# State-space scan: the LayerNorm means and the projection moved ahead of one sum over states on TensorE

## The diff under test

In TensorE's order of a chunk, the extra group of bank P stood at the end of step 13 and that of bank Q at the end of step 14. Both now stand at step 12, in front of the sum of state 10 (which belongs to step 12). The spread of the next chunk's first B row, at step 13, is therefore behind both groups. Nothing else changes on any engine.

```diff
-        CONV_PE, XPROJ_PE, D_PE, OUT_PE, DT_PE, Z_PE, EP_PE, EQ_PE = 0, 3, 3, 4, 6, 11, 13, 14
+        CONV_PE, XPROJ_PE, D_PE, OUT_PE, DT_PE, Z_PE, EP_PE, EQ_PE = 0, 3, 3, 4, 6, 11, 12, 12
...
                     if s == D_PE:
                         skip_term(g, ch % 2)
+                    if s == EP_PE:
+                        extra_P(i, ch, first, last)
+                    if s == EQ_PE:
+                        extra_Q(i, ch, first, last)
                     for back, t in TOTAL[s]:
                         if before or not back:
                             total(g - back, t)
...
                     if after and s == Z_PE:
                         gate(i, ch + 1)
-                    if s == EP_PE:
-                        extra_P(i, ch, first, last)
-                    if s == EQ_PE:
-                        extra_Q(i, ch, first, last)
```

## The program it belongs to

```python
xn = layer_norm(xf, norm_g, norm_b)              # over 512 channels
chunks = ...                                     # 4 groups of 128 channels
def step(h, inp):                                # 16 states, 256 inner channels
    dt_t, B_t, C_t, x_t = inp
    h = exp(dt_t * A) * h + (dt_t * x_t) * B_t
    y = einsum('bds,bs->bd', h, C_t)
...
y = (y + xc * D_param) * silu(z)
ym = y @ out_proj_w.T + skip_scale * chunks
y = layer_norm(ym, norm_g, norm_b)
y = y @ proj_w.T + proj_b
```

## Baseline

| what | value |
|---|---|
| median of 3 | 11097.92 us |
| profiled execution | 11097.78 us, span 11095.9 us |
| busy: PE, DVE, ACT, POOL | 82%, 85%, 60%, 71% |
| 4000 to 6000 us: DVE, POOL, PE, ACT busy | 1835.76, 1740.30, 1614.69, 1397.02 us of 2000 |
| granted TensorE clock in that stretch | 0.93 |

### Its profile

The page is one execution under the profiler, slowest core; times in us unless marked ns, Lnnn a source line. Parts: engine busy times, 40 slices in busy tenths (PEclk is TensorE's granted clock), DMA queues, the critical chain, the costliest instruction groups (busy, mean ns, idle before and its releaser), DMA issues. The chain is left out here.

```text
span 11095.9 us, 127558 instructions
## 1 busy us (share of the span) xinstructions
PE 9116.8 (82%) x28836; PEld 3740.9 (34%) x28836; DVE 9470.1 (85%) x9166; ACT 6678.8 (60%) x10154; POOL 7874.2 (71%) x4310
## 2 busy tenths in 40 slices
PE   3788887887888878788888887878868999999997
PEld 1222222222222222222222222222225655655654
DVE  5999999999999999999999999999975777777775
ACT  3777667676767776766767677676743333333332
POOL 2988888888888888888888888888862333333332
PEclk9899899999999999999999999999988999999998
DMA  5333333333333333343333333334331011011010
GB/s 173 88 95 91 102 90 95 104 95 100 91 92 97 90 100 92 91 107 93 101 92 90 99 90 98 95 93 105 91 92 26 25 28 29 25 29 29 25 29 20
DMA packets 531592, 885.88 MB, mean 80 GB/s; under 512 B 79736, under 2 KB 218144, under 8 KB 528544
## 3 DMA queue, kind: packets, MB, share of 16 engines
q1 hardware_dynamic: 530720, 876.36, 30.0%
HBM read 528.99 MB, written 75.50 MB: 54 GB/s over the span
## 5 line engine op out<-in xcount | busy, mean ns | idle before, releaser
L966 POOL TENSOR_TENSOR hc<-h,cq 128x1024 f32<-128x1024 f32 x2048 | 4793.3, 2359 | 735.8 <-DVE h L822 581.6
L713 ACT ACTIVATE dA<-dt,A 128x512 f32<-128x512 f32 x4096 | 2777.5, 687 | 2348.1 <-DVE h L822 2324.1
L822 DVE TENSOR_TENSOR_SCAN h<-dA,state,dbx 128x512 f32<-128x512 f32 x3200 | 3892.0, 1266 | 217.4 <-ACT dA L713 198.8
L571 PE MATMUL yp<-hc,both 128*64 128x512 f32 x8192 | 2234.3, 649 | 1199.0 <-POOL hc L966 1198.3
L805 DVE TENSOR_TENSOR dbx<-u,bB 128x1024 f32<-128x1024 f32 x1600 | 1950.6, 1219 | 126.5 <-issue 34.7
L571 PEld LDWEIGHTS yp<-hc,both 128*64 128x64 f32 x8192 | 471.8, 141 | 2744.9 <-POOL hc L966 1930.6
L561 PE MATMUL bB<-dbc,sel 128*128 128x512 f32 x2048 | 1244.1, 692 | 76.0 <-DVE dbx L805 75.9
L956 POOL TENSOR_TENSOR dbp<-u,bq 128x1024 f32<-128x1024 f32 x448 | 1054.8, 2354 | 270.2 <-DMA bq<-cd 207.6
L822 DVE TENSOR_TENSOR_SCAN h<-dA,state,dbp 128x512 f32<-128x512 f32 x896 | 1098.7, 1268 | 13.1 <-POOL dbp L956 13.0
L1917 POOL TENSOR_TENSOR a_X<-a_X,a_qn 128x512 f32<-128x512 f32 x128 | 208.1, 1657 | 879.8 <-PE a_bc L1291 758.5
L1927 POOL TENSOR_TENSOR a_half<-a_l 128x256 f32<-128x256 f32 x256 | 187.9, 734 | 863.0 <-DVE a_l L1788 863.0
(11 more groups left out here) (244 smaller groups left out, 14199.5 us busy)
## 6 DMA issues: line engine op xcount, KB each, us to landing
cq<-cd SPq DMA_DIRECT2D x1024, 256.0 KB, 3.9
dt<-dt SPq DMA_DIRECT2D x1024, 128.0 KB, 2.3
u<-u SPq DMA_DIRECT2D x1024, 128.0 KB, 2.3
bq<-cd SPq DMA_DIRECT2D x896, 128.0 KB, 3.6
xs<-in_x_dram SPq DMA_DIRECT2D x16, 2048.0 KB, 7.8
xn<-in_x_dram SPq DMA_DIRECT2D x32, 1024.0 KB, 5.3
xr<-in_x_dram SPq DMA_DIRECT2D x32, 1024.0 KB, 5.3
x<-xr SPq DMA_DIRECT2D x32, 1024.0 KB, 5.0
```

Of the source, the lines that this page charges most:

```text
L571: ins = mm(yp[m * HALF:(m + 1) * HALF, s % 2, :], k["both"][:, :], hc[s % HR][:, m, :], start=False, stop=(s >= NS - 2))
L713: A(dA[:, m, :], dt2[q][:, s % 2, m, :], ACT.Exp, scale=k["A"][:, s % 2 * NM + m, s // 2:s // 2 + 1]).then_inc(dA_ready, 1)
L822: nc.vector.tensor_tensor_scan(h[s % HR][:, m, :], dA[:, m, :], src[:, m, :], start, ALU.mult, ALU.add).then_inc(scan_done, 1)
L966: tt(hc[s % HR][:, :, :], h[s % HR][:, :, :], cq[part % 2][:, kk % CPAIRS, :].unsqueeze(1).broadcast_to([P, NM, T]), ALU.mult).then_inc(hc ...
```

## Expected

VectorE was taken to bound the scan stage. Waits removed against the new wait for the spread gave +7 us per four chunks, +220 us in all; somewhat less was taken: 11280 us, 8 in 10 between 11130 and 11390.

## Timing with the edit

Run time went up by 1.7%.

The change makes the kernel slower: 11289.69 us median of 4 runs (11275.99 to 11293.98) against 11097.11 us (11092.65 to 11100.88) for the kernel before, a ratio of 1.0172 with a 95% interval of 1.016 to 1.0184. The work is the same (127558 instructions in both); what changed is who waits for whom.

A forecast was written before the change was run, and what follows sets the result against it.

The forecast's parts named there:

- The waits that the change removes: VectorE at a chunk's end: waits for the extra groups should go, 3.79 us plus about 0.9 at the first bank.
- The wait that it makes: VectorE's product before a chunk's last scan waits for the spread B row: 3.2 us at full clock, 5.3 at half clock.
- The half clock: TensorE idles some 3.6 us before the first group; some five matmuls at half clock add 2.1 us a chunk.
- The forecast's other side: TensorE's clock stays full, each chunk 2.1 us better, kernel ends at about 11045 us; chance of faster 0.14.
- The forecast's own sum: Chunk kinds of the scan stage: about 0.6, +3.7, +1.5 and +1.2 us lost; +7 per four chunks, times 32: +220 us.

The follow-up runs named there:

- the four trial kernels: Changed kernel with: spread ahead of both groups, 10829.53 us; groups behind state 10's sum, 11050.75; gate's bank Q matmul issued four times, 11438.49; idle stretch filled with zeros, 11112.79.

## Looking back

### Why the prediction was right

The kernel went from 11097.11 to 11289.69 us; 11280 us had been forecast, within 11130 to 11390. **The main cause:** the two early groups hold back the spread of the next chunk's first B row, and VectorE, the busiest engine, waits for that before it can go on to the last scan of the chunk: 554.5 us in 124 waits, where it was 27.5 us before. With the spread alone put ahead of the groups the kernel took 10829.53 us, and that wait was 17.0 us.

**The waits that the change removes.** It was forecast that VectorE would no longer wait for the means and the projection. Right: 319.3 us of such waits became 36.1, and all of these lie behind the last chunk, at the end of the stage, where the kernel before has 37.2 us of them. Within the chunks 282.2 us became nothing. The forecast had both groups move by two steps; the one in bank P moves by one only, which changes nothing in the sum.

**The wait that it makes.** Forecast: 3.2 us a chunk at full clock and 5.3 with five of eight matmuls at half clock, since TensorE does both groups and two sums first. Right in kind and a little too large: a chunk whose first group ran at full clock (3.70 us) had a wait of 2.81 us, one with a first group of 5.40 us a wait of 4.51, and the mean is 4.5. The half clock cost 1.7 us there, where 2.1 had been forecast. A product that stands idle holds the scan behind it on VectorE: that scan reads another product, which GpSimd had ready by 4050.49 us, and yet it starts only at 4056.35, 1.14 us after the late start of the product in front of it at 4055.21. The Trainium skill, Perfetto Trace Analysis, section Per-engine timelines, has VectorE as a strict first-in, first-out queue. The trace agrees.

**The half clock.** Forecast: without the sum of state 10 in front of it, the first group comes after a longer idle stretch and part of it runs at half clock (1.2 instead of 2.4 GHz). Right. Before the change the first groups took 683 to 723 ns a matmul instruction, with no idle time right in front of them, and after it 784 to 900. A run shows what that is worth: with eight matmul instructions on zeros in that idle stretch and nothing else altered, the mean matmul instruction of the first groups came to 605 to 663 ns, the granted clock from 2000 to 4000 us rose from 0.90 to 0.93, and the kernel took 11112.79 us, 177 us less. The Trainium skill, TensorE: Matmul & The Clock Gate, section Why this matters for your kernels, advises against idle gaps between bursts of matmuls because the clock falls back to half. Two chunks of the changed kernel agree, with idle stretches of 4.18 us (5.40 us for the group, granted clock 0.68) and of 2.31 us (3.70 us, granted clock 1.00). The length of the last stretch does not decide by itself: with the gate's matmul in bank Q issued four times instead of once, the two kinds of mean groups came after the same 30.4 us of idle time in all (15 groups each) and took 840 and 605 ns a matmul instruction.

**Where terms of the sum were off.** The forecast's other side, a full clock and 11045 us, was too good: with the idle stretch filled the kernel is still 0.15% (0.06 to 0.25) slower than the one before. Waits for the products that GpSimd makes were left out of the sum. They went from 13.0 to 76.2 us in the changed kernel and stood between 64.2 and 89.4 us in the four trial kernels, which all keep the groups at step 12. No run tried their cause, but the trace shows where they come from. In the changed kernel 30 of the 31 lie in one chunk of four, the one in which GpSimd also scales a LayerNorm's values. First the kernel before, then the changed one:

```profile
4112.01 1.96 PE L475 MATMUL bP<-xc,w_xp 128*128 128x512 f32 x4 [0.91 <-ACT xc L667]
...
4128.66 2.46 DVE L822 TENSOR_TENSOR_SCAN h<-dA,state,dbp 128x512 f32<-128x512 f32 x2 [0.43 <-POOL dbp L956]
```

```profile
4203.30 3.75 PE L475 MATMUL bP<-xc,w_xp 128*128 128x512 f32 x4 [4.72 <-ACT xc L667]
...
4222.30 2.46 DVE L822 TENSOR_TENSOR_SCAN h<-dA,state,dbp 128x512 f32<-128x512 f32 x2 [2.78 <-POOL dbp L956]
```

A projection of the next chunk (bP from xc) now comes after a longer idle stretch of TensorE, 4.72 us instead of 0.91, and runs at half clock (granted clock 0.50 over it, 1.00 before). So the chunk's first sum, which gives GpSimd a product buffer back, starts 5.97 us after that projection's start instead of 3.60. From the sum's start to the waiting scan it is 13.0 us in both kernels. By this reading the half clock after an idle stretch is behind this wait too, and filling the stretch ahead of the groups did not reach it.

Two terms on the good side were left out as well: the waits for decays fell by 65.8 us and those without a visible releaser by 34.5. The forecast's own sum gave +7 us for four chunks, or +220 us, from which something was taken off by judgement; measured were +193, or 6.0 for four chunks. That the total came out within 10 us owes something to that choice and to errors cancelling, and so to luck.

**What it was not.** The late sums of states 10 and 11 might have kept GpSimd's four product buffers occupied. With the spread first they still stand behind both groups, GpSimd waits 203.9 us for TensorE (140.4 before, 257.9 in the changed kernel), and the kernel is nonetheless the fastest measured, at 10829.53 us.

### What to carry to other kernels

When work is moved earlier on an engine that runs in order, look at what it is put in front of, and compare when that is wanted with when it can now end; the wait that the move removes is only half of the sum. Here the same move was worth -2.4% with one two-instruction matmul put ahead of it and +1.7% without. And read the idle stretch that the move opens on TensorE: a group that starts after it may run partly at half clock, so that a move that looks neutral at full clock is a loss.

### What the runs showed of the hardware that was not expected

More work made the kernel faster: 1.9 us of matmuls on zeros in each chunk took 177 us off, because the groups behind them then ran at full clock. It mattered what the fill stood in front of: matmuls put in the same stretch ahead of the gate's end made ScalarE wait 266.6 us, and the kernel took 11438.49 us. The gate ran mostly at half clock there (1090 ns for a matmul in bank P, where the second group has 592), but by an estimate from one chunk the repeats would have come too late at full clock as well.
